# A decoder layer on eight cores: a new order table for all engines, and wq, wk and wv loaded by halves of their columns

## The diff under test

The table `STEPS` is replaced as a whole: the same items stand at other steps and places, which also changes the rotation of the PSUM banks. `wr` is loaded ahead of `x_t`. `wq` and `wk` are loaded by halves of their columns (both row halves of 512 columns in one transfer), in the order wq half 0, wk half 0, wq half 1, wk half 1, in place of by rows; `wv` follows by halves too. A product waits for the pieces that it reads. The two weight pieces whose low part GpSimd makes are now the second halves of wk and wv. No product, copy or sum is added or left out. Most of the table's lines are left out here:

```diff
--- before.py
+++ after.py
@@ -51,95 +51,99 @@
 STEPS = {
     -7: (
-        "XS@0 TX/0@0 SPLIT/0@0 TW/0@0 TC/2@0 R/0@0 TC/0@0 TC/1@0 TW/1@0 TC/3@0 TW/2@0 CONST/0@0 TW/3@0 "
-        "TW/4@0 RS/0@0 SPLIT/1@0 RS/1@0",
-        "R/1@0 TW/5@0 TW/6@0 CONST/1@0 SPLIT/2@0",
-        "",
+        "TW/0@0 TC/1@0 SPLIT/0@0 XS@0 TX/0@0 TC/3@0 CONST/0@0 R/0@0",
+        "RS/0@0 CONST/1@0 SPLIT/1@0",
+        "RS/1@0 TC/0@0 TC/2@0 TW/1@0 TW/2@0 R/1@0 SPLIT/2@0 R/2@0 C/0@0 TW/3@0 SPLIT/3@0 TW/4@0 Q/0@0 "
+        "TW/5@0 BW/0@0 C/1@0 TW/6@0 RS/2@0 BR/0@0",
     ),
-    -6: ("BW/0@0 Q/0@0 R/2@0", "C/0@0", ""),
-    -5: ("SPLIT/3@0", "BW/1@0", ""),
-    -4: ("RS/2@0 C/1@0 C/2@0", "SPLIT/4@0 Q/1@0 BR/0@0", "K/0@0 BW/2@0"),
-    -3: ("", "", "SPLIT/5@0 BR/1@0 TX/1@0 R/3@0"),
-    -2: ("C/3@0 BW/3@0 K/1@0 C/4@0", "", "TW/7@0"),
-    -1: ("SPLIT/6@0 BR/2@0 XS@1 TC/4@0 BW/4@0 K/2@0 BR/3@0 SCORE", "Q/2@0 C/5@0 BW/5@0 TW/8@0", "TX/2@0 V/0@0"),
-    0: ("", "BR/4@0 RS/3@0 BR/5@0 Q/3@0", ""),
-    1: ("SCORE C/6@0 R/0@1", "RS/0@1", "C/7@0"),
-    2: ("R/1@1", "C/0@1 BW/6@0 SPLIT/7@0 WEIGH", "LDX@0 V/1@0 SPLIT/8@0 BW/7@0 TC/6@0 BR/6@0 TW/9@0 K/3@0 TW/10@0"),
-    3: ("SCORE", "TC/7@0", "BW/0@1 Q/0@1"),
-    4: ("BR/7@0 BW/1@1 TW/11@0 C/1@1 RS/1@1 RS/2@1 K/0@1 R/2@1 WEIGH BW/2@1 SPLIT/9@0 TW/12@0 V/2@0", "", ""),
-    5: ("SPLIT/10@0", "BR/0@1 BR/1@1 BR/2@1 TW/13@0 C/2@1 CS@0 SCORE Q/1@1", "BW/3@1"),
-    6: ("", "BW/4@1 SPLIT/11@0 C/3@1 TW/14@0 V/3@0 BR/3@1 WEIGH", ""),
...
-    37: ("GB/2@0 SCORE BR/2@3", "R/3@3", ""),
-    38: ("C/4@3", "FC/3@0 WEIGH V/0@3", ""),
-    39: ("K/1@3", "SCORE", "GB/3@0 BR/3@3 MO/0@0 BR/4@3"),
-    40: ("HG/1@0 K/2@3", "Q/2@3 WEIGH", "HG/2@0 WON@1 V/1@3 WO@1 BW/5@3"),
...
-    46: ("RT@1", "KX@2 WEIGH", "LDX@3 V/3@3"),
-    47: ("SCORE", "", ""),
-    48: ("", "GX@1 VX@2 GA@1 GATE@1 WEIGH", ""),
-    49: ("SCORE WP/0@3", "", "GT@1 WP/1@3"),
-    50: ("", "WPN@3 WPT@3 FC/0@1", "WEIGH"),
...
-    66: ("WOT/1@3", "WO/1@3 RT/0@3 MO/2@2 MO/3@2", ""),
+    -6: ("", "", "BW/1@0 SPLIT/4@0"),
+    -5: ("", "Q/1@0 C/2@0", "SPLIT/5@0"),
+    -4: ("K/0@0 SPLIT/6@0 BW/2@0", "", "K/1@0 R/3@0"),
+    -3: ("TW/7@0 BR/1@0", "", ""),
+    -2: ("C/3@0 TX/1@0", "C/4@0 TW/8@0 SPLIT/7@0 BW/3@0", "RS/3@0"),
+    -1: ("SCORE BR/2@0 BW/4@0", "XS@1 TW/9@0 V/0@0", "BW/5@0 BW/6@0 BR/3@0 Q/2@0 K/2@0 R/0@1"),
+    0: ("BR/4@0", "C/5@0 C/6@0", ""),
+    1: ("", "RS/0@1 SCORE BR/5@0 Q/3@0", ""),
+    2: ("TC/6@0 C/7@0 BR/6@0", "K/3@0 SPLIT/8@0 WEIGH", "V/1@0 TW/10@0 C/0@1 R/1@1"),
+    3: ("SCORE TC/4@0 BW/7@0", "RS/1@1 R/2@1", "BW/0@1"),
+    4: ("BR/7@0", "Q/0@1 C/1@1 RS/2@1 SPLIT/9@0 SPLIT/10@0 WEIGH", "LDX@0 BW/1@1"),
+    5: ("TW/11@0 SCORE TX/2@0 BR/0@1 V/2@0 TW/12@0", "K/0@1 TC/7@0 Q/1@1", ""),
+    6: ("C/2@1 SPLIT/11@0 V/3@0 WEIGH", "", ""),
...
+    37: ("", "MO/0@0 SCORE C/3@3 C/4@3 MO/1@0 GB/2@0", "TX/7@0"),
+    38: ("HG/2@0 V/0@3", "R/3@3 GB/3@0", "BR/1@3 WEIGH BW/3@3"),
+    39: ("SCORE K/1@3", "RS/3@3", ""),
+    40: ("C/5@3 BR/2@3 HG/3@0", "MO/2@0 BW/4@3 K/2@3 WEIGH", "QX@2"),
...
+    46: ("KX@2 WEIGH", "", ""),
+    47: ("BR/5@3 SCORE", "BR/6@3", "RT@1 BW/7@3"),
+    48: ("GX@1 LN3@0 BR/7@3 VX@2 ST@0", "", "WEIGH"),
+    49: ("", "SCORE WP/0@3 GA@1 GATE@1", "WP/1@3"),
+    50: ("LDX@3 WPN@3 CS@3 FC/0@1 WPT@3 ST@1", "", "WEIGH GT@1 FC/1@1"),
...
+    66: ("WOT/1@3", "GX/0@3", ""),
     67: (
-        "GX/0@3 LN2/1@3 GX/1@3",
-        "FC/0@3 X2T/1@3 FC/1@3 MON@2 GA/0@3 GATE/0@3",
-        "X2L/1@3 GT/0@3 RT/1@3 FC/2@3 GB/0@3 FC/3@3",
+        "GX/1@3 LN2/1@3 RT/0@3",
+        "X2L/1@3 GA/0@3 FC/0@3 GATE/0@3 FC/1@3 X2T/1@3 FC/2@3 ST@2 MO/2@2 GT/0@3",
+        "RT/1@3 GA/1@3",
     ),
     68: (
-        "HG/0@3 GB/1@3 FC/4@3 GA/1@3",
-        "MO/0@3 GATE/1@3 GB/2@3 GT/1@3 FC/5@3 ST@2 MOT@2 HG/1@3 FC/6@3 GB/3@3 HG/2@3 MO/1@3 GB/4@3 GB/5@3 "
-        "HG/3@3 HG/4@3 FC/7@3 ST/0@3",
-        "GB/6@3 HG/5@3 HG/6@3 MO/2@3 ST/1@3 LN3@2 GB/7@3 HG/7@3 MON/0@3 MOT/0@3 MO/3@3 MO/4@3 MON/1@3 "
-        "MO/5@3 MOT/1@3 MO/6@3 MO/7@3 LN3/0@3 LN3/1@3",
+        "MO/3@2 GB/0@3 GB/1@3 GATE/1@3 HG/0@3 FC/3@3 MON@2 FC/4@3 GB/2@3",
+        "HG/1@3 HG/2@3 FC/5@3 MOT@2 GT/1@3 MO/0@3 ST/0@3 FC/6@3 GB/3@3 GB/4@3 MO/1@3 HG/3@3 HG/4@3 MO/2@3 "
+        "GB/5@3 GB/6@3 MO/3@3 ST/1@3 FC/7@3 MO/4@3",
+        "HG/5@3 LN3@2 MON/0@3 HG/6@3 GB/7@3 MO/5@3 HG/7@3 MOT/0@3 MON/1@3 MO/6@3 LN3/0@3 MOT/1@3 LN3/1@3 "
+        "MO/7@3",
...
-SPLIT_ON_POOL = (3, 5)
+SPLIT_ON_POOL = (4, 6)
...
-        def chunks(src, halves_of, cols, factor):
-            return [(src[k * P:(k + 1) * P], [t[:, k * cols:(k + 1) * cols] for t in halves_of], factor) for k in range(KC)]
+        def half(src, halves_of, c, factor):
+
+            cols = slice(c * HD // 2, (c + 1) * HD // 2)
+            return [(src.rearrange("(k p) n -> p k n", p=P)[:, :, cols],
+                     [t[:, :].rearrange("p (k n) -> p k n", k=KC)[:, :, cols] for t in halves_of], factor)]
...
         split_w = whole(wr, wr_s, 4 * R3, 1.0)
-        split_w += chunks(wq, wq_s, HD, -1.0 / 8.0) + chunks(wk, wk_s, HD, 1.0) + chunks(wv, wv_s, HD, 1.0)
+        for c in range(2):
+            split_w += half(wq, wq_s, c, -1.0 / 8.0) + half(wk, wk_s, c, 1.0)
+        split_w += half(wv, wv_s, 0, 1.0) + half(wv, wv_s, 1, 1.0)
         EARLY = len(split_w)
         split_w += [(wg_t.rearrange("(k p) n -> p k n", p=P),
                      [wg_s[:, :].rearrange("p (k d n) -> p k d n", k=KC, d=2)[:, :, d, :] for d in range(2)], 1.0)]
@@ -554,7 +563,9 @@
         @block.tensor
         def _(te):
 
-            first_use = {"R": 1, "Q": 3, "K": 5, "V": 7, "RT": EARLY + 1, "QX": EARLY + 2, "KX": EARLY + 3, "VX": X_SPLIT,
+            first_use = {("R", 1): 1, ("R", 2): 1, ("R", 3): 1, ("Q", 1): 2, ("Q", 2): 4, ("K", 1): 3, ("K", 2): 5, ("V", 0): 6,
+                         ("V", 2): 7}
+            first_item = {"RT": EARLY + 1, "QX": EARLY + 2, "KX": EARLY + 3, "VX": X_SPLIT,
                          "FC": X_SPLIT + 4, "MO": NW}
             users = [None, None, None]
 
@@ -581,11 +592,8 @@
                 what, n, g = it
                 F = free_bank(it)
                 te.wait_ge(ld_xt, 16)
+                te.wait_ge(ld_w["RQK".index(what)], 16)
                 for k in range(KC):
-                    if what == "R" or k == 0 or what == "K":
-                        te.wait_ge(ld_w[0 if what == "R" else k + (1 if what == "Q" else 3)], 16)
-                    elif what == "Q":
-                        te.wait_ge(ld_w[2], 16)
                     if what == "R":
                         last = nc.tensor.matmul(F[0:R3, 0:N2], stage(0)[:, k, n * R3:(n + 1) * R3],
                                                 cols(raw, k, N2), start=k == 0, stop=k == KC - 1)
@@ -594,7 +602,7 @@
                         c = 2 * n + j
                         for k in range(KC):
                             last = nc.tensor.matmul(F[:, j * N2:(j + 1) * N2],
-                                                    stage((1 if what == "Q" else 3) + k)[:, c * P:(c + 1) * P],
+                                                    stage("RQK".index(what))[:, k, c * P:(c + 1) * P],
                                                     cols(raw, k, N2), start=k == 0, stop=k == KC - 1)
                 last.then_inc(pe[what], 1)
 
@@ -609,8 +617,10 @@
                 if it in DIRECT:
                     direct(it)
                     return
-                if g == 0 and n == sum(d[0] == what for d in DIRECT) and what in first_use:
-                    wait_split(te, first_use[what])
+                if g == 0 and (what, n) in first_use:
+                    wait_split(te, first_use[what, n])
+                if g == 0 and n == 0 and what in first_item:
+                    wait_split(te, first_item[what])
                 if what == "MO":
 
                     te.wait_ge(h_hi, 4 * g + n + 1)
```

More of the change, by code:

```diff
@@ L53 @@
     -7: (
-        "XS@0 TX/0@0 SPLIT/0@0 TW/0@0 TC/2@0 R/0@0 TC/0@0 TC/1@0 TW/1@0 TC/3@0 TW/2@0 CONST/0@0 TW/3@0 "
-        "TW/4@0 RS/0@0 SPLIT/1@0 RS/1@0",
-        "R/1@0 TW/5@0 TW/6@0 CONST/1@0 SPLIT/2@0",
-        "",
-    ),
[53 rows of a table removed]
-    47: ("SCORE", "", ""),
-    48: ("", "GX@1 VX@2 GA@1 GATE@1 WEIGH", ""),
-    49: ("SCORE WP/0@3", "", "GT@1 WP/1@3"),
-    50: ("", "WPN@3 WPT@3 FC/0@1", "WEIGH"),
-    51: ("LN1@3 TX/7@0 FC/1@1 GB/0@1 SCORE", "GB/1@1", "X1T@3"),
-    52: ("FC/2@1 X1L@3 WEIGH HG/0@1", "CS@3", "HG/1@1 GB/2@1"),
@@ L118 @@
[L118 to L128, removed]
@@ L129 @@
-    64: ("MO/0@2", "GB/3@2 WEIGH HG/2@2 X2T/0@3", "MO/1@2 HG/3@2"),
-    65: ("X2L/0@3", "WON/1@3", ""),
-    66: ("WOT/1@3", "WO/1@3 RT/0@3 MO/2@2 MO/3@2", ""),
+        "TW/0@0 TC/1@0 SPLIT/0@0 XS@0 TX/0@0 TC/3@0 CONST/0@0 R/0@0",
+        "RS/0@0 CONST/1@0 SPLIT/1@0",
+        "RS/1@0 TC/0@0 TC/2@0 TW/1@0 TW/2@0 R/1@0 SPLIT/2@0 R/2@0 C/0@0 TW/3@0 SPLIT/3@0 TW/4@0 Q/0@0 "
+        "TW/5@0 BW/0@0 C/1@0 TW/6@0 RS/2@0 BR/0@0",
+    ),
+    -6: ("", "", "BW/1@0 SPLIT/4@0"),
+    -5: ("", "Q/1@0 C/2@0", "SPLIT/5@0"),
@@ new lines @@
```

(30 more changed lines are left out.)

## What the kernel has to compute

```python
def _attn_forward(X, Wq, bq, Wk, Wv, Wproj, bproj, Wr, br, b_nd):
    Q = (X @ Wq + bq).reshape(b, t, h, dq).transpose(0, 2, 1, 3)
    K = (X @ Wk).reshape(b, t, h, dq).transpose(0, 2, 1, 3)
    V = (X @ Wv).reshape(b, t, h, dq).transpose(0, 2, 1, 3)
    R = (X @ Wr + br).reshape(b, t, h, nb).transpose(0, 2, 1, 3)
    d = jnp.arange(t)[:, None] - jnp.arange(t)[None, :]
    valid = (d >= 0) & (d < maxlen)
    bias = jnp.where(valid, 0.0, NEG).astype(jnp.float32)
    D_ntT = jnp.where(valid[None, :, :], b_nd[:, jnp.clip(d, 0, maxlen - 1)], 0.0)
    extra = jnp.einsum('bhtn,ntp->bhtp', R, D_ntT)
    logits = jnp.einsum('bhtd,bhpd->bhtp', Q, K) / math.sqrt(dq) + bias + extra
    W = jax.nn.softmax(logits, axis=-1)
    A = jnp.einsum('bhtp,bhpd->bhtd', W, V)
    A = A.transpose(0, 2, 1, 3).reshape(b, t, h * dq)
    return A @ Wproj + bproj
...
# _L0_xattn_ref: causal attention of q = x over k = v = ctx, 16 heads of 16, then @ Wo.T
# _L0_ffn_ref: 8 experts, the best 2 by router logits, softmax of the two, gelu, weighted sum
x = _layernorm(x + _L0_attn_ref(x, ...))
x = _layernorm(x + _L0_xattn_ref(x, ctx_1024, ctx_1024, ...))
x = _layernorm(x + _L0_ffn_ref(x, ...))
```

## Where the time went without the edit

| | |
|---|---|
| median of three runs | 347.68 us (345.5, 347.77, 347.68) |
| profiled execution | 345.83 us |
| span of its slowest core (7) | 344.0 us |
| PE (TensorE) busy | 317.1 us, 92% |
| VectorE, ScalarE, GpSimd busy | 236.5, 203.0, 123.6 us |

### Its profile

One profiled execution on the slowest core, in us unless ns is written; L12 is line 12 of the kernel. 1 busy time (PEld: TensorE's weight loads), 2 busy tenths in 40 slices (PEclk: granted clock), 3 DMA queues, 4 the chain that ended last, 5 costly groups with the idle time before them and its releaser, 6 DMA issues.

```text
span 344.0 us, 8488 instructions; the slowest of 8 cores (340.0 to 344.0 us)
## 1 busy us (share of the span) xinstructions
PE 317.1 (92%) x2852; PEld 286.8 (83%) x2852; DVE 236.5 (69%) x978; ACT 203.0 (59%) x692; POOL 123.6 (36%) x137
## 2 busy tenths in 40 slices
PE   0599989998899999999999999999999998999993
PEld 0488879888788889899889999999788986888993
DVE  0566767746767587668765855686867678887675
ACT  2566677646585467567555877358548973791210
POOL 2025343211422434343222333533423833346222
PEclk9899999999999999999999999999999999999999
DMA  6857886854441022641110223042000000100001
GB/s 155 273 186 172 256 221 202 229 152 148 95 112 58 8 68 92 164 148 31 48 51 0 92 71 89 33 135 94 23 0 3 2 1 2 33 0 2 1 2 61
DMA packets 19031, 30.19 MB, mean 88 GB/s; under 512 B 2230, under 2 KB 8886, under 8 KB 18990
## 3 DMA queue, kind: packets, MB, share of 16 engines
q1 hardware_dynamic: 18990, 29.67, 30.4%
HBM read 19.96 MB, written 9.70 MB: 86 GB/s over the span
## 4 chain that ended last, share of the span: by engine, by line
PE 59%; DVE 10%; issue 9%; DMA 9%; POOL 6%; ACT 5%; SPq 1%; DVEq 0%; POOLq 0%; ACTq 0%
PE ps_f L572 8%; PE ps_f L573 7%; PE ps_f L574 7%; PE ps_t L802 7%; PE ps_mo L642 6%; PE ps_s L787 5%; PE ps_mo L628 5%; POOL prob L1358 5%; DMA k_t<-in_wq 3%; ACT prob L937 3%; PE ps_av L825 3%; PE ps_av L831 3%; DMA bias_scratch<-c_s 2%; PE ps_f L716 2%; DMA x<-in_wpj_t 2%
## 5 line engine op out<-in xcount | busy, mean ns | idle before, releaser
L937 ACT ACTIVATE prob<-prob,low 128x128 f32<-128x128 f32 x256 | 99.6, 391 | 62.2 <-DVE low L1250 61.8
L1358 POOL TENSOR_TENSOR prob<-prob,inv 128x512 f32<-128x512 f32 x64 | 67.9, 1061 | 142.6 <-DVE inv L1259 142.6
L1270 DVE COPY prob_t<-ps_t 128x512 f32<-128x512 f32 x64 | 44.0, 687 | 21.1 <-PE ps_t L802 19.2
L937 ACT ACTIVATION_READ_ACCUMULATOR prob<-prob,low 128x1 f32 x256 | 48.0, 188 | 0.0
L802 PE MATMUL ps_t<-const,prob 128*128 128x128 f32 x256 | 40.3, 280 | 5.9 <-POOL prob L1358 5.4
L802 PEld LDWEIGHTS ps_t<-const,prob 128*128 128x128 f32 x256 | 28.2, 140 | 12.5 <-POOL prob L1358 9.6
L1250 DVE CUSTOM_DVE_ANT_0 prob<-ps_s,const 128x128 f32<-128x128 f32 x128 | 29.5, 285 | 4.0 <-PE ps_s L787 3.7
L1250 DVE CUSTOM_DVE_ANT_0 prob<-ps_s,bias 128x128 f32<-128x128 f32 x128 | 29.3, 285 | 4.2 <-PE ps_s L787 3.7
L642 PE MATMUL ps_mo<-wp_s,at 128*128 128x256 f32 x128 | 29.3, 381 | 0.0
L1067 DVE TENSOR_TENSOR c_s<-const,ps_f 128x512 f32<-128x512 f32 x32 | 21.6, 678 | 8.7 <-DMA bias_scratch<-c_s 4.5
L642 PEld LDWEIGHTS ps_mo<-wp_s,at 128*128 128x128 f32 x128 | 23.7, 190 | 3.3
(11 more groups left out here) (192 smaller groups left out, 893.0 us busy)
## 6 DMA issues: line engine op xcount, KB each, us to landing
bias_scratch<-c_s SPq DMA_DIRECT2D x32, 264.0 KB, 2.9
bias<-bias_scratch SPq DMA_DIRECT2D x32, 256.0 KB, 4.3
raw<-in_x_t SPq DMA_DIRECT2D x4, 256.0 KB, 4.3
at<-in_wv SPq DMA_DIRECT2D x2, 512.0 KB, 5.3
raw<-in_ctx_t SPq DMA_DIRECT2D x4, 256.0 KB, 4.7
xn<-in_x SPq DMA_DIRECT2D x4, 256.0 KB, 4.0
wp_s<-in_wproj SPq DMA_DIRECT2D x2, 512.0 KB, 6.9
x<-in_wfc_t SPq DMA_DIRECT2D x4, 256.0 KB, 4.5
```

The source lines that it names most:

```text
L937: nc.scalar.activation(p[:, h * T:(h + 1) * T], p[:, h * T:(h + 1) * T], ACT.Exp, bias=low[k % 2][:, h:h + 1], scale=-1.0, accum_out=total ...
L1270: nc.vector.tensor_copy(prob_t[k % 2][:, :], TP[:, :]).then_inc(prob_out[kind], 1)
L1358: nc.gpsimd.tensor_tensor(p, p, inv[k % 2][:, :].unsqueeze(2).to_broadcast([P, 4, T]), ALU.mult).then_inc(normed[kind], 1)
```

## A guess before measuring

TensorE was taken as the limit, so only its idle time could be won. Sum: 347.7 - 2.5 (start) - 2.7 (waits for scaled probabilities) + 1 (new gaps) = 343.5 us, range 339 to 348.5 us.

## Timing with the edit

The kernel now needs 0.53% less time.

The changed kernel took 344.17 us (median of 20 runs; 346.09 for the kernel before in 20 runs beside it). The ratio of the times is 0.9947, 95% interval 0.9922 to 0.9971: faster by 0.5%, about 1.8 us. Forecast were 343.5 us and a gain of 4.2 us from 347.7; the time lies in the range, the gain is less than half of the one summed up.

The account below looks back on a forecast made before the run.

Parts of the forecast that it names:

- What bounds the kernel: Whole kernel: TensorE is the limit, every product stays, so only its idle time can be won, 27 us.
- The waits for scaled probabilities: Steady part: nine TensorE waits for probabilities scaled on GpSimd sum to 5.4 us; slack behind hand-overs removes half, 2.7 us.
- The start: First Q product's 3.5 us wait for wq: one column half suffices, R/2 fills the gap; 2.2 to 3.5 us, counted 2.5.
- `wr` loaded ahead of `x_t`: At the start: loading wr before x_t may add a few tenths of a us of gain.
- The new gaps: Whole order: about 800 reordered items also make new gaps, for which 1 us is put back.
- Second products beside score products: Placing second products beside score products changes the place of few items; given nothing.
- The likeliest case: Whole kernel: faster by over 1%, chance 0.52.
- the slower case: A late transfer holds TensorE once or twice for 2 to 3 us, the 5.4 us of waits double: 351 us; chance 0.16.

## Looking back

### Why the prediction was right on the direction and too high on the gain

(Two marks are used below: the first and the 13th of the 64 scalings of attention weights on GpSimd, `prob<-prob,inv`; the 13th starts at about 90 us. "The first part" is the order of all engines' work up to step 14 of the table, which ends near there.)

**What bounds the kernel: right.** The prediction said that TensorE is the limit, that no product is left out, and that the change can only win idle time. TensorE's busy time is 317.1 us before and 318.5 after on the slowest cores. In the two traces the mean core is 3.9 us shorter, and TensorE's gaps behind the first product are 3.2 us shorter; over all runs the mean core lost 2.6 us.

**The main cause of the result** is the new order of the first part. With the new first part and the new loads alone the kernel took 0.9957 of the time before (2.0 us less on the mean core), with the new order from step 15 on alone 0.9992 (0.4 us less, within the noise of 0.5), and with the whole change 0.9947 (2.6 us less). With the whole new order and the old loads it took 0.9958 (2.3 us less); with the new loads and the old order 1.0063, slower. The first part without the new loads and without the later order was not run alone; that it carries the gain is what these four leave.

What it removes are stalls of TensorE. Two traces have the old first part with the old loads and two the new one with the new loads. In them TensorE's idle time from its first product to the 13th scaling is 6.7 and 5.9 us against 4.0 and 3.7, and the 13th scaling starts at 91.3 and 90.6 us against 88.6 and 87.7. Up to 20 us the idle time fell from 2.9 and 2.8 us to 1.7 and 1.6, from 20 to 40 us it rose from 1.3 and 1.6 to 1.8 and 1.7, and from 40 us on, where slots, bias pieces and weight transfers run together, it fell from 2.5 and 1.5 to 0.6 and 0.3. The last stretch has the larger part, and the new order has it with the old loads too (0.6). Which of the moved items does it was not tried. TensorE's waits from 40 to 93 us on the slowest core before (core 7):

```profile
PE ps_t L802 <- POOL prob L1358: 3.2, 3, 1.3
PE ps_f L683 <- DVE r_st L1058: 0.5, 1, 0.5
PE ps_f L572 <- ACT qkv L897: 0.2, 1, 0.2
```

and after (core 5):

```profile
PE ps_t L812 <- POOL prob L1368: 0.9, 1, 0.9
PE ps_f L583 <- ACT k_t L902: 0.3, 1, 0.3
```

A wait for a scaling on GpSimd is the end of a chain. The chain of waits of core 7 before, from 62 us on, begins with a transfer:

```profile
62.76 5.22 DMA bias_scratch<-c_s
68.07 0.06 DVE c_s L1067
...
71.93 5.76 DMA x<-in_wpj_t
77.70 0.64 ACT wpj_s_hi L858
```

VectorE and ScalarE stand in their one order at an item whose data is late (5.22 us for a bias write, 5.76 for a weight piece), and the next slot's sums and exponentials stand behind it. Not every core is hit: before the change the way from the first to the 13th scaling took 57.3 to 58.2 us on four cores and 60.4 to 61.3 on the other four; after it 56.4 to 58.1 on all. That fits more slack behind the hand-overs, but it is one execution each: with the old first part and the new order behind it, the way took 56.4 to 58.4 us on six cores and over 59 on two only.

**The waits for scaled probabilities, 2.7 us of 5.4: right in size, in part by luck.** The prediction let slack behind the hand-overs remove half of TensorE's 5.4 us of waits for them. They fell to 2.6 us on the slowest core, by 2.8, and from 4.3 to 2.4 us in the mean of the cores. But 2.3 of the 2.8 lay between 40 and 93 us, not in the loose stretch from 258 to 301 us that the prediction pointed at, and with the old first part and the new order behind it the mean is 2.4 us as well, 0.8 of it before 93 us where the kernel before has 2.1. So a good part of this fall is one execution against another and not the order.

**The start, 2.5 us for the shorter wait of the first Q product: this step failed.** The prediction took the distance between two pieces' splits on ScalarE (2.2 us) for time won. TensorE's idle time up to 20 us fell by 1.2 us, that from 20 to 40 us rose by about 0.3, so 0.9 us stand where 2.5 were put. The piece that the first Q product needs landed at 11.9 us in the mean in place of 13.5, 1.5 us earlier and not 2.2, and the product started no earlier at all (14.1 us in place of 13.6; 13.4 with the new start alone), as other work now stands ahead of it. The first scaling starts 0.8 us earlier (31.3 in place of 32.1). Three things show in the traces. First, the piece is one of several transfers under way at once: the first half lands at 10.0 us on one core and at 14.3 on another, and on late cores ScalarE's order (split of that half ahead of the eviction of R/1) adds up to 2 us; with the two swapped the product started at 13.2 us and the kernel was no faster (0.9960). Second, the wait comes back later, as the rise from 20 to 40 us shows. Third, GpSimd's subtraction now runs beside VectorE's copies. The timeline of core 5, after, GpSimd and then VectorE:

```profile
20.56 2.37 POOL L1326 TENSOR_TENSOR wk_s_lo<-vx,wk_s_hi 128x1024 fp32r<-128x1024 f32 x1 [11.59 <-ACT wk_s_hi L868]
```

```profile
15.86 0.35 DVE L1066 TENSOR_SCALAR r_st<-r_f,const 120x256 fp32r<-120x256 f32 x1
...
20.57 2.50 DVE L1066 TENSOR_SCALAR r_st<-r_f,const 120x256 fp32r<-120x256 f32 x1
```

The same copy takes 0.35 us alone and 2.50 us beside the subtraction. But taking this away gained nothing: with the subtraction moved to VectorE the copy was short again and the kernel took 0.9962; on core 4 a later `c_s` (a piece of the bias, which VectorE writes) then waited 1.8 us for a bias write. The engines of the first 35 us wait for transfers in turn (the DMA engines are busy 0.73 of the window from 15 to 20 us on core 5 and 0.89 on core 0), and the two edits just told, which each took away one wait, left the time as it was within its interval. A third, the load of `x_t` for group 1 issued 4 us earlier, took 0.9921 (0.9883 to 0.9958), which overlaps with the change's own interval. Whether that load holds the start is open.

**`wr` loaded ahead of `x_t`, "a few tenths": not seen.** The first product waits for `x_t` in place of `wr` and starts at 7.5 to 8.0 us in the mean in the six traces with this order, at 7.4 to 7.8 in the three without.

**The new gaps, 1 us given back: a guess that nothing measured.** Visible is a few tenths of a us more idle time from 20 to 40 us. The prediction set its guess on about 800 reordered items; the table has 503 entries.

**Second products beside score products, nothing: not tested alone.** All of the order from step 15 on gives about 1 us in the trace, from the 13th scaling to the end (250.1 us with the first part alone changed, 249.1 with all of it), and 0.4 us on the mean core, within the noise, when it stands alone.

**How near the forecast time came is partly luck.** It was 343.5 us and 344.2 was measured, but the sum started from 347.7 us, the median of three runs, where 20 runs beside the change gave 346.1. That start, 1.6 us too high, hid most of a gain forecast 2.3 us too large (4.2 against 1.9). The likeliest case, faster by over 1%, did not come. The price of the slower case does not add up either: 347.7 less 2.5, plus 5.4 and 2 to 6 for the holds, is 352.6 to 356.6 us and not 351.

**What was left out: the slowest core.** The prediction added terms of one core. The metric is the slowest of eight, and the mean core's 2.6 us became 1.9 on the slowest. In the trace the cores of the changed kernel fall in two groups by what happened at 10 to 23 us:

| core, after | ScalarE starts on wq's first half | granted clock at half, before the last few us | first scaling | span |
|---|---|---|---|---|
| 0 | 10.5 us | never | 28.9 us | 335.0 us |
| 7 | 10.8 | never | 29.7 | 335.6 |
| 3 | 11.3 | never | 30.4 | 336.2 |
| 4 | 10.7 | never | 29.5 | 336.5 |
| 2 | 14.3 | 14.3 us on, for 6.8 us | 33.5 | 339.4 |
| 6 | 11.7 | 18.5 us on and 240.3 us on, for 3.4 us each | 31.5 | 340.4 |
| 1 | 13.9 | 16.4 us on and 241.6 us on, for 3.4 us each | 33.0 | 341.0 |
| 5 | 13.6 | 16.5 us on, for 6.8 us | 34.1 | 341.1 |

The windows of core 0 and of core 5, after, from 15 to 20 us (length, busy time of PE, PEld, DVE, ACT, POOL, granted clock, DMA share, GB/s) show both parts, fewer products and the lower clock:

```profile
15.00:20.00 5.00, 4.52 (x31) 4.13 (x30) 4.96 (x6) 4.43 (x8) 2.37 (x1) 1.00 0.89 252
```

```profile
15.00:20.00 5.00, 4.49 (x17) 3.53 (x18) 4.59 (x7) 3.75 (x7) 0.00 (x0) 0.65 0.73 224
```

All four late cores had TensorE standing for 1.0 to 2.0 us at least once between 11 and 17 us, and then the clock fell to half, 1.2 of 2.4 GHz; none of the four others stood longer than 0.7 us there. In the kernel before three cores fell after gaps of 1.8 to 4.0 us (spans 343.2 to 344.0 us), but four others had gaps of 1.8 to 3.3 us and kept the clock. So at the start a gap goes before the fall, and doesn't always bring it. At half clock for 6.8 us a core can lose at most 3.4 us. How much of the 4 to 5 us between the groups is the late landing and how much the clock was not separated. On cores 1 and 6 a part has nothing to do with the start: with their second fall, the way from the 13th scaling to the end took 250.5 and 250.8 us, where the cores without it took 249.1 to 249.5.

On the blocked copy the Trainium skill (SBUF — State Buffer, section "Who interferes with whom") says that VectorE's fast copies and GpSimd share one pair of ports, and that whoever comes first holds it for its whole instruction. The times agree: 2.50 us beside a subtraction of 2.37 us, 0.35 us without it. That the ports are the reason no run here shows.

### What to carry to other kernels

A wait at the head of the chain is worth what the next condition leaves of it: before it is put into a sum, look at which transfer or eviction lands next, on the earliest and the latest core. Where every engine walks one fixed order, a late transfer stops all that stands behind its item. Here a new order gained 2.3 us on the mean core with the loads left alone, and loading the first operand in other pieces lost 2.4 us in the old order and gained 0.3, within the noise, in the new one. For a metric that takes the slowest of eight cores, look at a late core too: here 2.6 us on the mean core were 1.9 on the slowest. And where single executions differ by a us, read a stall from several traces before it is put down to an edit: TensorE's idle time from 40 us to the 13th scaling was 2.5 and 1.5 us in two traces with the same order and loads up to there.

### What the runs showed of the hardware that was not expected

- The same load, 512 KB issued at 3.6 to 3.7 us, lands between 10.0 us (core 4) and 14.3 us (core 2) on the eight cores of one execution, with the same program and the same order of issue. Which core is slowest differs from run to run: over 19 runs the cores' mean spans lie between 337.4 and 339.5 us, while the slowest of a run is 3.6 us above the mean of its eight on average.
- A VectorE copy of 120x256 took 0.35 us alone and up to 2.50 us beside a GpSimd subtraction of 128x1024 (2.37 us); the ones with a start behind it took what was left of it.
- TensorE's granted clock fell to half for 3.4 or 6.8 us at 14 to 20 us on three cores before and on four after the change. After the change it fell on two cores at 240 us too; all eight had the same gap of 0.6 to 0.7 us there, and six kept the clock.
